# Edge counts on GpSimd from a ring of one-hots, broad pairs by tensor_scalars, adjacency sections of their own widths

### What does this kernel compute?

```
edge_index = stack([src, dst])
# layer 0: two SAGE convolutions, mean over incoming edges
agg  = segment_sum(x[src], dst);  cnt = segment_sum(1, dst)
out  = (agg / max(cnt, 1)) @ Wl + bl + x @ Wr        # twice, batch norm and relu between
# layer 1: segment_sum((x @ lin1)[src] * filter(edge_attr, edge_weight), dst)
# layer 2: two relational convolutions, segment_sum(xt[rel, src], dst)
# layer 3: segment_sum((h @ kernel)[src] * edge_weight, dst), selu
```

### What does the change do?

- Counts: the count matmuls and the count plane go. VectorE makes `dst_hot` for two groups at once into a ring of four, GpSimd adds the one-hots of each unit's two chunks and adds the sum into `agg[:, 1]` by columns, on each partition for itself. Sums over partitions are made in `sage_hidden` by matmuls with ones; the inverse counts for the second layer are picked from the diagonal at the head of the second round.
- Order: section 0 is built first, then the four gathered groups run, then sections 1 to 12; the count one-hots of all 192 groups are spread over those sections.
- Pairs: from `w` = 12 on, four tensor_scalars write one contiguous one-hot each, and the matmul reads it contiguously.
- Sections: each has a width of its own, 204 to 270 columns, in products, saves, loads and clears.

```diff
-SEC_COLS = 272
+SEC_COLS = (268, 252, 270, 247, 238, 267, 240, 261, 221, 230, 243, 252, 204)
+MOST_COLS = max(SEC_COLS)
-PLANES = N_TILES + 1
+TALL_WIN = 12
+FIRST_BUILT = 1
+RING = 4
...
@@ sage_hidden, tensor @@
-                        nc.tensor.matmul(ps[6 + q % 2][:, 0:n * P], ones[:, :], h_cols[:, 1, t * P:(t + n) * P], start=True, stop=True
+                        nc.tensor.matmul(ps[6 + q % 2][:, 0:n * P], ones[:, :], agg[:, 1, t * P:(t + n) * P], start=True, stop=True
...
@@ sage_hidden, vector @@
+                        nc.vector.tensor_scalar(agg[:, 1, cols], ps[6 + q % 2][:, 0:n * P], 1.0, None, ALU.max).then_inc(capped_z.sem, 1)
+                        dve.wait_ge(capped_z.sem, capped_z.at(q + 1))
+                        link(nc.vector.reciprocal(agg[:, 1, cols], agg[:, 1, cols]), chain_v, dve)
+                        nc.vector.tensor_tensor(m_cols[:, cols], agg[:, 0, cols], agg[:, 1, cols], ALU.mult).then_inc(m_ready.sem, 1)
...
+        def own_inverses(dve):
+            for q, (t, n) in enumerate(QUADS):
+                eye = ident[:, :].rearrange("p (o c) -> p o c", o=1).broadcast_to([P, n, P])
+                own = h_cols[:, 1, 0:n * P].rearrange("p (t c) -> p t c", c=P)
+                link(nc.vector.tensor_tensor(own, agg[:, 1, t * P:(t + n) * P].rearrange("p (t c) -> p t c", c=P), eye, ALU.mult), chain_v, dve)
+                link(nc.vector.tensor_reduce(inv_count[:, t:t + n], own, AX.X, ALU.add), chain_v, dve)
...
@@ build_tensor @@
-                            nc.tensor.matmul(bank[:, 0:N_TILES * w], part_wide[g % 2][:, :, j], pair_wide[g % 2][:, 0:N_TILES * w, j],
-                                             start=(j % UNIT_CHUNKS == 0), stop=(j % UNIT_CHUNKS == UNIT_CHUNKS - 1))
-                        for j in range(u * UNIT_CHUNKS, (u + 1) * UNIT_CHUNKS):
-                            last = nc.tensor.matmul(bank[:, N_TILES * w:PLANES * w], ones_b[:, :], dst_hot[:, g % 2, 0:w, j],
+                            pairs = pair_hot[g % 2][:, j, 0:N_TILES * w] if w >= TALL_WIN else pair_wide[g % 2][:, 0:N_TILES * w, j]
+                            last = nc.tensor.matmul(ADJ[unit % 4][:, 0:N_TILES * w], part_wide[g % 2][:, :, j], pairs,
                                                     start=(j % UNIT_CHUNKS == 0), stop=(j % UNIT_CHUNKS == UNIT_CHUNKS - 1))
...
@@ build_vector @@
-                hot(dst_hot[:, b, 0:w, :], dst_16, w)
                 hot(part_wide[b], part_16, P)
-                hot(pair_wide[b][:, 0:N_TILES * w, :], pair_16, N_TILES * w).then_inc(pairs_ready.sem, 1)
+                if w >= TALL_WIN:
+                    for j in range(GROUP):
+                        last = nc.vector.tensor_scalar(pair_hot[b][:, j, 0:N_TILES * w], iota_pair[:, 0:N_TILES * w],
+                                                       a_pair[:, g * GROUP + j:g * GROUP + j + 1], None, ALU.is_equal)
+                else:
+                    last = hot(pair_wide[b][:, 0:N_TILES * w, :], pair_16, N_TILES * w)
+                last.then_inc(pairs_ready.sem, 1)
...
                     if g + 1 < A_GROUPS:
                         hots(g + 1)
+                    if g >= section_end(FIRST_BUILT - 1):
+                        count_hots(dve, due[g - section_end(FIRST_BUILT - 1)])
                     add_units(g, k)
...
-                into = agg[:, 1, bass.ds(column, SEC_COLS)]
-                nc.vector.tensor_tensor(into, into, adj[k % 2][:, N_TILES, :], ALU.add).then_inc(counts_added.sem, 1)
...
+        def count_hots(dve, pairs):
+            for c in pairs:
+                g = 2 * c
+                w = window_of(g)
+                if c >= RING:
+                    dve.wait_ge(counted.sem, (c - RING + 1) * 2 * UNITS)
+                into = dst_hot[:, c % RING, 0:w * 2 * GROUP].rearrange("p (w g j) -> p w g j", g=2, j=GROUP)
...
+                nc.vector.tensor_tensor(into, ramp, edges, ALU.is_equal).then_inc(dst_ready.sem, 1)
+
+        def build_counts(pool):
+            for c in range(A_GROUPS // 2):
+                w = window_of(2 * c)
+                pool.load(unit_bases, unit_base_i[0:1, 2 * c * UNITS:2 * (c + 1) * UNITS])
+                pool.wait_ge(dst_ready.sem, c + 1)
+                if c:
+                    pool.wait_ge(counted.sem, c * 2 * UNITS)
+                each = dst_hot[:, c % RING, 0:w * 2 * GROUP].rearrange("p (w u j) -> p u w j", u=2 * UNITS, j=UNIT_CHUNKS)
+                nc.gpsimd.tensor_tensor(dst_sum[:, :, 0:w], each[:, :, :, 0], each[:, :, :, 1], ALU.add).then_inc(chain_g.sem, 1)
+                pool.wait_ge(chain_g.sem, chain_g.at(c + 1))
+                for u in range(2 * UNITS):
+                    column = pool.snap(unit_bases[u], min_val=0, max_val=NODES)
+                    if u:
+                        pool.wait_ge(counted.sem, c * 2 * UNITS + u)
+                    into = agg[:, 1, bass.ds(column, w)]
+                    nc.gpsimd.tensor_tensor(into, into, dst_sum[:, u, 0:w], ALU.add).then_inc(counted.sem, 1)
...
@@ edge_round, vector, after the gathered turn @@
+                    if counts:
+                        dve.wait_ge(summed.sem, left * SLOTS + 1)
+                        dve.sem_inc(gathers_summed.sem, 1)
+                        build_vector(dve, range(FIRST_BUILT, SECTIONS))
```

More of the change, by code:

```diff
@@ L63 @@
 assert all(n % 2 == 0 and w <= A_WIN for _, _, n, w in SEGMENTS) and sum(n for _, _, n, _ in SEGMENTS) == A_GROUPS
-assert PLANES * A_WIN <= BANK and SEC_COLS <= BANK and A_WIN <= WIN
+assert N_TILES * A_WIN <= BANK and MOST_COLS <= BANK and A_WIN <= WIN
 class Tally:
@@ L117, in build_gnn @@
         further_rel = sb("further_rel", [P, GROUP])
-        adj_mem = sb("adj_mem", [P, 2 * PLANES * SEC_COLS])
-        adj = [adj_mem[:, b * PLANES * SEC_COLS:(b + 1) * PLANES * SEC_COLS].rearrange("p (t d) -> p t d", d=SEC_COLS) for b in range(2)]
+        adj_mem = sb("adj_mem", [P, 2, N_TILES * MOST_COLS])
+        adj = [adj_mem[:, k % 2, 0:N_TILES * cols].rearrange("p (t d) -> p t d", d=cols) for k, cols in enumerate(SEC_COLS)]
+        adj_flat = adj_mem[:, :, :].rearrange("p b c -> p (b c)")
         a_pair = sb("a_pair", [P, A_GROUPS * GROUP])
@@ L124, in build_gnn @@
         unit_col_i = sb("unit_col_i", [1, A_UNITS], i32)
-        sec_col_i = sb("sec_col_i", [1, A_UNITS], i32)
+        unit_base_i = sb("unit_base_i", [1, A_UNITS], i32)
+        sec_col = sb("sec_col", [1, SECTIONS])
+        sec_col_i = sb("sec_col_i", [1, SECTIONS], i32)
         iota_pair = sb("iota_pair", [P, N_TILES * A_WIN], fp16)
-        ones_b = sb("ones_b", [P, P], bf16)
-        dst_hot = sb("dst_hot", [P, 2, A_WIN, GROUP], bf16)
+        ident_b = sb("ident_b", [P, P], bf16)
+        dst_hot = sb("dst_hot", [P, RING, A_WIN * 2 * GROUP], bf16)
+        dst_sum = sb("dst_sum", [P, 2 * UNITS, A_WIN])
         pair_16 = h_cols[:, 1, 0:A_GROUPS * 2].bitcast(fp16)
@@ L255, in build_gnn @@
         adj_added = tally("adj_added")
-        counts_added = tally("counts_added")
+        counted = tally("counted")
+        dst_ready = tally("dst_ready")
+        gathers_summed = tally("gathers_summed")
         product_made = tally("product_made")
@@ L335, in _ @@
                                                  base=3, pattern=[[0, P]], channel_multiplier=-1), chain_g, pool)
-                    nc.gpsimd.memset(ones_b[:, :], 1.0)
                     nc.gpsimd.iota(iota_i, pattern=[[1, N_TILES * A_WIN]], base=0, channel_multiplier=0).then_inc(wanted.sem, 1)
-                    for _, g, n, w in SEGMENTS:
+                    for k, g, n, w in SEGMENTS:
                         nc.gpsimd.memset(win_row[:, g * UNITS:(g + n) * UNITS], float(w))
-                        last = nc.gpsimd.memset(last_row[:, g * UNITS:(g + n) * UNITS], float(SEC_COLS - w))
+                        last = nc.gpsimd.memset(last_row[:, g * UNITS:(g + n) * UNITS], float(SEC_COLS[k] - w))
                     last.then_inc(rows_made.sem, 1)
-                    nc.gpsimd.memset(adj_mem[:, :], 0.0)
+                    nc.gpsimd.memset(adj_flat, 0.0)
                 @block.scalar
@@ L351, in _ @@
                         last = nc.scalar.copy(sec_row[:, at], half_row[:, g * UNITS:g * UNITS + 1].broadcast_to([P, n * UNITS]))
+                    last.then_inc(taken_s.sem, 1)
+                    for k, (g, n) in enumerate(SEC_GROUPS):
+                        last = nc.scalar.copy(sec_col[:, k:k + 1], half_row[0:1, g * UNITS:g * UNITS + 1])
                     last.then_inc(taken_s.sem, 1)
@@ L411, in _ @@
                     nc.vector.tensor_copy(unit_col_i[:, :], col_row[0:1, :])
-                    nc.vector.tensor_copy(sec_col_i[:, :], sec_row[0:1, :])
+                    nc.vector.tensor_copy(unit_base_i[:, :], half_row[0:1, 0:A_UNITS])
+                    dve.wait_ge(taken_s.sem, 2)
+                    nc.vector.tensor_scalar(sec_col_i[:, :], sec_col[:, :], float(AGG - MOST_COLS), None, ALU.min)
                     nc.vector.tensor_reduce(worst[:, 0:1], group_max, AX.X, ALU.max)
```

(95 more changed lines are left out.)

52 lines of the change are left out of this document (23 added, 29 removed).

### Where does the old version spend its time?

One profiled execution on the slowest core, in us unless ns is written; L12 is line 12 of the kernel. 1 busy time (PEld: TensorE's weight loads), 2 busy tenths in 40 slices (PEclk: granted clock), 3 DMA queues, 4 the chain that ended last, 5 costly groups with the idle time before them and its releaser, 6 DMA issues. The chain is left out here.

```text
span 4150.0 us, 59303 instructions
## 1 busy us (share of the span) xinstructions
PE 2924.0 (70%) x14241; PEld 2181.4 (53%) x14241; DVE 2029.3 (49%) x6532; ACT 1239.1 (30%) x3060; POOL 2332.8 (56%) x2448
## 2 busy tenths in 40 slices
PE   2799989888888888876555556556655655555598
PEld 1455558666666666654444555444443434333376
DVE  7888742366666666663333333343343444444412
ACT  1012220222222222243333333433343444444310
POOL 3000000177777777735777777775577777777610
PEclk9999989878787778786555555566766666667698
DMA  3122207322222222223222222223322233322165
GB/s 84 68 102 102 101 24 276 131 74 72 74 72 72 74 72 72 74 91 102 53 52 53 52 86 52 86 52 122 113 86 85 56 93 93 100 86 85 45 225 187
DMA packets 130355, 373.59 MB, mean 90 GB/s; under 512 B 45057, under 2 KB 65384, under 8 KB 121794
## 3 DMA queue, kind: packets, MB, share of 16 engines
q0 software_dynamic: 76800, 157.44, 14.8%
q1 hardware_dynamic: 53442, 214.80, 14.1%
HBM read 261.10 MB, written 110.97 MB: 90 GB/s over the span
## 5 line engine op out<-in xcount | busy, mean ns | idle before, releaser
L1134 POOL DMA_INDIRECT rows<-rel_table,cur_idx x1568 | 1499.9, 957 | 604.0 <-issue 455.9
L1190 PE MATMUL ps<-onehot,rows 128*128 128x64 f32 x4800 | 927.4, 359 | 893.2 <-DMA rows<-rel_table,cur_idx 741.8
L1190 PEld LDWEIGHTS ps<-onehot,rows 128*128 128x128 f32 x4800 | 853.0, 267 | 1062.6 <-issue 769.4
L1296 ACT ACTIVATE h_cols<-m_cols,agg 128x128 bf16<-128x128 bf16 x2304 | 691.6, 387 | 1166.3 <-DVE m_cols L1411 1166.3
L1134 POOL DMA_INDIRECT rows<-table,cur_idx x832 | 793.7, 954 | 344.3 <-issue 235.3
L1379 DVE TENSOR_TENSOR agg<-agg,ps 128x64 f32 (+1 forms) x600 | 133.7, 223 | 920.7 <-PE ps L1190 905.1
L1222 PE MATMUL ps<-m_cols,h_cols 128*128 128x100 bf16 (+10 forms) x2304 | 473.6, 382 | 117.9 <-ACT h_cols L1296 117.8
L954 PE MATMUL ps<-adj_mem,h_rows 128*128 128x272 f32 x1950 | 492.1, 407 | 0.9 <-DVE adj_mem L1024 0.9
L1222 PEld LDWEIGHTS ps<-m_cols,h_cols 128*128 128x128 bf16 x2304 | 263.1, 130 | 281.2 <-issue 160.8
L954 PEld LDWEIGHTS ps<-adj_mem,h_rows 128*128 128x128 f32 x1950 | 371.5, 195 | 72.5 <-DVE adj_mem L1024 1.0
L1184 PE MATMUL ps<-sq_w,adj_mem 128*128 128x128 f32 x1584 | 407.0, 396 | 0.0
(11 more groups left out here) (197 smaller groups left out, 2536.3 us busy)
## 6 DMA issues: line engine op xcount, KB each, us to landing
sec_dram<-adj_mem SPq DMA_DIRECT2D x22, 3400.0 KB, 11.0
adj_mem<-sec_dram SPq DMA_DIRECT2D x22, 1768.0 KB, 6.9
adj_mem<-sec_dram SPq DMA_DIRECT2D x22, 1632.0 KB, 6.9
rows<-rel_table,cur_idx POOLq DMA_INDIRECT x1568
adj_mem<-in_attr_cols SPq DMA_DIRECT2D x204, 100.0 KB
rows<-table,cur_idx POOLq DMA_INDIRECT x832
rel_table<-h_cols SPq DMA_DIRECT2D x25, 512.0 KB, 2.6
rel_table<-m_cols SPq DMA_DIRECT2D x25, 512.0 KB, 2.6
```

Source lines behind the costliest of these rows:

```text
L1134: nc.gpsimd.indirect_dma_start(rows[:, s, j, :], None, source, bass.IndirectOffsetOnAxis(ap=cur_idx[:, s, j:j + 1], axis=0)).then_inc(gath ...
L1190: last = nc.tensor.matmul(into[:, 0:WIN], rows[:, s, j, :], hot[:, j, :], start=(j == 0), stop=(j == GROUP - 1))
L1296: last = nc.scalar.activation(weight_hot[m][:, p, j, :], part_hot[m][:, j, :], ACT.Copy, scale=a_weight[:, p, edge])
```

### What were the times without the change?

| | us |
|---|---|
| median of three runs | 4149.5 |
| the runs | 4147.32 to 4151.77 |
| the profiled execution, its own time | 4151.72 |
| span of its profile | 4150.0 |

### What was predicted before the run?

The prediction took TensorE alone to bound the second round, VectorE with TensorE close behind the build; -14 (second round) -14 (last round) -34 (build) -5 (node means) = -67 us, so 4083 us, range 4045 to 4120.

### Faster or slower?

Change in run time: -1.8%.

| | us |
|---|---|
| before, median (4 runs, 4147.32 to 4151.77) | 4149.16 |
| changed, median (4 runs, 4074.12 to 4076.14) | 4074.82 |
| ratio, 95% interval | 0.9821 (0.9804 to 0.9838) |
| changed, the profiled execution, its own time and span | 4075.45, 4073.7 |

The change takes 74.3 us off; 67 were forecast, with a range of 4045 to 4120. The page of the changed kernel: busy totals, then tenths in slices of 101.8 us.

A forecast was written before the change was run, and what follows sets the result against it.

The forecast's parts named there:

- The two multiplying rounds lose 14 us each: Second adjacency round and last round, TensorE-bound: sections hold 3193 columns instead of 3536, so 14 us falls away in each.
- About 35 of VectorE's 44.8 us of waiting for TensorE in the build vanish: Adjacency build: count matmuls go, products shrink, broad one-hots are read contiguously; about 35 us of the additions' wait vanishes.
- Broad one-hots by tensor_scalars cost VectorE 20 us more: VectorE's path in the build: four tensor_scalars of 351 ns against one operation of 1142 ns; 20 us taken, up to 30.
- Halved count one-hots, no count plane to add to the counts and one plane of 26 less in each half group save 27 us: VectorE's path in the build: one-hots -14 us, the count plane's addition 5.8 us and gaps, one plane fewer -5 us.
- Contention with GpSimd costs VectorE 8 us: Build: GpSimd's five small additions for two groups are allowed 8 us for what they cost VectorE.
- GpSimd stays off the path if two groups take under 3.6 us: Build: GpSimd, idle before, gets five small additions for two groups, off the path if a pair stays under 3.6 us.
- The case for slower: Build: GpSimd needs over 5 us for two groups, the ring holds VectorE back, time near 4215 us; slower: chance 0.07.
- The node means get one or two passes fewer per quad: Node-mean preparation: one or two passes fewer for each quad, -5 us.
- The diagonal counts hide under the second round's products: Head of the second round: picking the counts from the diagonal hides under that round's products.

### Why was the prediction right, and which step of it was not?

The change saved 74.3 us (4149.16 to 4074.82) where 67 were forecast. Its causes, by putting parts back one at a time: moving the counts alone (with the new order and node means), with old widths and old pairs, saved 23 us; giving the sections their own widths on top of that saved 40 more (33 where the pairs are already contiguous); making broad pairs by tensor_scalars saved the last 11 (18 where the widths are still 272). **The narrower sections are the largest part**, and 28 us of theirs, 13.8 in the second round and 13.9 in the last, lie where TensorE alone sets the pace. Each of these totals has an interval of some 7 us to either side; the smaller parts rest on the start of the node means, which end the build: 557.8 us before, 528.5 with the counts alone, 514.5 with the widths too, 506.8 with all. The granted clock is not behind the gain: it is 1.00 in the second and the last round of both kernels, and 0.94 before and 0.91 now in the build (60 to 500 us).

Point by point:

- *The two multiplying rounds lose 14 us each, because their columns fall from 3536 to 3193 and TensorE is 100% busy.* Right: 167.4 to 153.6 us, and 149.1 to 135.2 us of products. With all sections at 272 columns again the kernel took 4109.12 us; the second round took 167.9 us, and the build grew by only 3.
- *About 35 of VectorE's 44.8 us of waiting for TensorE in the build vanish.* Nearly right: 15.0 us are left, 29.8 went. That the count matmuls were behind it was half the truth: with them alone left out of the old kernel the wait falls to 28.6 us and the kernel takes 4129.84 us.
- *Broad one-hots by tensor_scalars cost VectorE 20 us more, at four times 351 ns against 1142 ns.* Mis-sized: all six broad forms together went from 93.7 us of busy time to 97.8, that is +4. The 351 ns had little to do with the gathers beside it, for in the build one took 341 ns. But they overlap: four start and end within 1.10 us, not 1.36. The row read before the change already said so: 25.3 us busy for 88 operations is 288 ns each, less than the mean length of 351 ns.
- *Halved count one-hots, no count plane to add to the counts and one plane of 26 less in each half group save 27 us.* About right in busy time: one-hots of 33.8 us became 18.9, the plane's 5.8 us with its 2.8 us of idle time went, the additions fell from 178.6 to 173.3 us: 29 us. Not all of it is time, for one-hots overlap with their neighbours too: with the counts left out altogether the last 19 us of one-hots go, and the build is only 11.9 us shorter, with 2.9 us more waiting for TensorE.
- *Contention with GpSimd costs VectorE 8 us.* Not seen: with counts left out altogether VectorE's additions took 452 ns each, beside the counts 451, and its tensor_scalars 97.7 us in both.
- *GpSimd stays off the path if two groups take under 3.6 us.* Right: its 128 us of work and 71 us of waiting for its own results make 199 / 96 = 2.1 us for two groups, and it stood idle for VectorE's one-hots for 205.6 us. The case for slower, over 5 us for two groups, didn't come near.
- *The node means get one or two passes fewer per quad (four tiles, 512 nodes), -5 us.* **This step failed:** the stage grew from 59.5 to 66.0 us. Passes were counted and none was priced, and one of the new ones is a reciprocal of all 512 elements. It took 3353 ns where the max on the same elements just before it, a tensor_scalar from PSUM, took 684, and it stands on the chain max, reciprocal, product. The old kernel took reciprocals of four elements per partition at 178 ns. VectorE so comes from one quad to the next in 4.72 us (507.99 to 512.71) where the old kernel needed 3.06 (563.29 to 566.35). With a multiplication by one (426 ns) in place of the reciprocal the kernel took 4065.94 us, about 10 less, and the stage 55.8 us, 3.7 under the old one: the fewer passes do save nearly what was forecast, and the reciprocal takes it away and more.
- *The diagonal counts hide under the second round's products.* Right: the passes that pick them run on VectorE from 582.9 to about 592 us, and TensorE is busy for all of 583 to 600 us.

GpSimd's waiting, in the list of waits of the changed kernel up to the node means:

```profile
POOL dst_sum L1091 <- DVE dst_hot L1080: 205.6, 91, 70.7
...
POOL agg L1098 <- POOL agg L1098: 52.3, 288, 0.5
POOL agg L1098 <- POOL dst_sum L1091: 18.7, 96, 0.5
```

And the old reciprocal, then the chain of one quad of the new node means:

```profile
L810 DVE RECIPROCAL inv_count<-inv_count 128x4 f32<-128x4 f32 x6 | 1.1, 178 | 0.2
...
512.71 0.68 DVE L812 TENSOR_SCALAR agg<-ps 128x512 f32<-128x512 f32 x1
...
513.43 3.35 DVE L814 RECIPROCAL agg<-agg 128x512 f32<-128x512 f32 x1
...
516.82 0.69 DVE L815 TENSOR_TENSOR m_cols<-agg 128x512 f32<-128x512 f32 x1
```

That the sum came out so near is in part luck, because its errors had opposite signs: 16 us too much was charged for the one-hots and 8 for contention, while the node means came out 11.5 us dearer than forecast and the waits shrank by 5 us less. Nor do the measured terms add up exactly: those of the build (waits -29.8, broad pairs +4, counts -29) make -55 where the build lost 51.0, and some 4 us of the total lie in gather rounds that differ by 7 between two runs with the same code there (3187.8 and 3180.8 us).

One rival for the build's gain finds no support in the traces: the order. The four gathered groups took 7.8 us at the end before (549.96 to 557.75 us) and take 8.0 in the middle now (148.81 to 156.79); moving them gained nothing of note. What stays open is an exact split of the build's gain between widths and pairs, since each is worth more without the other (3 to 14 us for the widths, 8 to 19 for the pairs, by the start of the node means); no run has the widths alone or the tensor_scalars alone in the otherwise unchanged kernel.

### What carries over to other kernels?

Where one engine is 100% busy at a steady clock, cut the columns that it streams and the time follows, here within half a microsecond of the forecast 14.3; do that before anything clever beside it. Where two engines are nearly level, work taken off the second still pays through the first one's waits, but two such cuts pay less together than their sum. Price every new operation from a row of the same operation at the same size, and take busy time over count, not the mean length, for operations that follow one another. Where rounds that nobody touched vary by several microseconds, read a small gain from the stage that it lies in.

### What did the runs show of the hardware?

- VectorE's reciprocal is slow per element: 953 ns for 128 elements per partition and 3353 for 512 are 6.25 ns for each further one, where a tensor_scalar from PSUM (273 and about 684 ns) makes 1.07 and one from SBUF (228 and 426 ns, in the reciprocal's place) 0.52. At four elements the two look alike, 178 and 170 ns. The Trainium skill, page "VectorE: DVE Perf Modes", section "First, the fixed hardware budget", says that the reciprocal runs as an iterative division with a repeat count of 8; this trace agrees in kind, at 5.8 and 12 times the other operation per element.
- A matmul whose moving operand steps four bf16 elements runs at about half speed: four of 475 columns in 1.85 us against 0.97 when contiguous, both at a granted clock of 1.00. The Trainium skill, page "SBUF — State Buffer", section "Door 1: The DMA port swizzle", would let bf16 be strided by up to eight elements for free; the measurement differs for TensorE's moving operand, and it decides.
- GpSimd beside VectorE loses, VectorE hardly does: GpSimd's 384 additions (shortest 193 ns, median 222, longest 799) took 102 us in all beside tensor_scalars and 120 in the run with one-operation pairs. VectorE's own additions kept their lengths in the changed kernel (451 against 452 ns with GpSimd idle), and its widest one-operation pairs took 1159 ns beside GpSimd against 1142 without. What GpSimd's additions take with VectorE idle no run shows. The Trainium skill, page "SBUF — State Buffer", section "Who interferes with whom", says that the two share a port pair as an exclusive lock, and that a tensor_tensor with both inputs in SBUF contends for it with GpSimd's reads; the longer additions and pairs agree with that in direction, but here nearly all of the loss is on GpSimd's side.
